# Moving the third convolution tap of the first 24 channel pairs from VectorE to GpSimd, with a new order at the head and the tail

### What is the reference?

```python
def ffn(x, w1, conv_w, conv_b, w2):          # B,S,1024 ; hidden 4096
    h = bit_linear(x, w1)                    # tokens to int8 range, weights to -1,0,1
    h = depthwise_conv1d(h.transpose(0, 2, 1), conv_w, conv_b)   # 3 taps, padding 1
    h = silu(h.transpose(0, 2, 1))
    return bit_linear(h, w2)
x = layernorm(x + attention(x, Wq, Wk, Wv))  # causal, one head of 1024
x = layernorm(x + ffn(x, w1, conv_w, conv_b, w2))
```

### What was edited?

For pairs 0 to 23 VectorE adds only tap 1; GpSimd multiplies the shifted buffer by tap 2 into a scratch tile (`prod`) and adds that to the ring. All who waited for VectorE's last tap now wait, for these pairs, for GpSimd's add. The residual of the last two output tiles is loaded ahead, and VectorE scales, adds and makes their statistics (bn_stats), where ScalarE, an accumulating DMA and ScalarE did it. Four orders change as well: the key casts at the start, P's transposes against the weight pieces, ScalarE's second copy against the norm, and the first unit's token scales, eight tiles earlier.

```diff
+    def taps_done(P):
+        if P < LAG:
+            return S["gT"], 2 * P + 2
+        return S["vT"], taps_before(P + 1)
...
+            def third_tap(P):                                   # GpSimd
+                for c in range(2):
+                    q = 2 * P + c
+                    ch = q % NH
+                    w.wait_ge(S["vT"], taps_before(P) + c + 1)
+                    w.wait_ge(S["gT"], q)
+                    e.tensor_scalar(prod[:, :], hs[P % 2][:, c * 514 + 2:c * 514 + 514],
+                                    convw[:, 3 * ch + 2:3 * ch + 3], None, OP.mult
+                                    ).then_inc(S["gProd"], 1)
+                    w.wait_ge(S["gProd"], q + 1)
+                    e.tensor_tensor(hslot(q), prod[:, :], hslot(q), OP.add).then_inc(S["gT"], 1)
...
             for n in range(STEPS):                              # GpSimd
+                if 0 <= n - 1 < LAG:
+                    third_tap(n - 1)
                 if n + 1 < NPAIR:
                     fill(n + 1)
                 if n < NPAIR:
...
             def pair_out(P):                                    # VectorE
-                w.wait_ge(S["vT"], 4 * (P - 1))
+                if P >= 2:
+                    w.wait_ge(*taps_done(P - 2))
...
             def taps(P):                                        # VectorE
-                for k in (1, 2):
+                for k in (1, 2) if P >= LAG else (1,):
...
-                if t == NTT - 1:
+                if t == NTT - 8:
                     unit_scales(0)
...
+            for k in range(2):                                  # VectorE, behind all steps
+                yt = LAST2 + k
+                o = ob[yt % 4]
...
+                e.scalar_tensor_tensor(
+                    o[:, :], bank(4 + 2 * k, 2), scale2[LASTU % 2][:, 2 + k:3 + k], o[:, :],
+                    OP.mult, OP.add).then_inc(S["vY"], 1)
+                w.wait_ge(S["vY"], 4 * k + 1)
+                e.bn_stats(st12[k][:, 0:6], o[:, 0:512]).then_inc(S["vY"], 1)
+                e.bn_stats(st12[k][:, 6:12], o[:, 512:1024]).then_inc(S["vY"], 1)
+                link("vY", 4 * k + 3, e.bn_aggr(mv[k], st12[k][:, :]))
...
-                if n in (0, 2, 4):
-                    key_cast(5 + n // 2)
+                if n == 6:                                      # ScalarE
+                    for k in range(5, 8):
+                        key_cast(k)
```

More of the change, by code:

```diff
@@ L231, in build_program @@
     junk = at("junk", [128, D], BF16, oE + 14400)
+    prod = at("prod", [128, 512], F32, oE + 14400)
     xq0 = at("xq0", [128, ND * 16], BF16, oL + 32768)
@@ L244, in build_program @@
         "pHead pRing pS pA pMean pSx pF1 pTm pBc pF2 pY pC0 "
-        "vCast aCast vHead vInit vS vL vU vE vT vM vF vQ vSx vTern vMean "
+        "vCast aCast vHead vY vInit vS vL vU vE vT vM vF vQ vSx vTern vMean "
         "aHead aRing aS aN aTap aSilu aSx aSx0 aC0 aSq aMax aYe aY1 aY2 aY aAbs "
-        "gInit gFill gSave gN gM gY").split()
+        "gInit gFill gSave gN gM gY gProd gT").split()
     S = {n: es.enter_context(nc.semaphore(n)) for n in stage_sems}
@@ L267, in build_program @@
     LASTU = NSEQ * NSB - 1
+    LAST2 = NTT - 2
     def evicted(u):
@@ L296, in head_place, with taps_before @@
         return QT[B % 2][:, ce * 512:(ce + 1) * 512]
+    def taps_before(P):
+        return 2 * min(P, LAG) + 4 * max(P - LAG, 0)
+    def taps_done(P):
+        if P < LAG:
+            return S["gT"], 2 * P + 2
+        return S["vT"], taps_before(P + 1)
     def hslot(q):
@@ L384, in _ @@
                     load_piece(0)
+                if len(slot_pieces(t)) == 2:
+                    transpose_p(t)
                 for _u in slot_pieces(t):
@@ L387, in _ @@
                     load_piece(next_piece)
-                transpose_p(t)
+                if len(slot_pieces(t)) < 2:
+                    transpose_p(t)
                 if t >= 2:
@@ L494, in save, with y_residual @@
                 e.tensor_copy(cv[:, c:c + 2, :], hv[:, :, 512:514]).then_inc(S["gSave"], 1)
+            def third_tap(P):
[9 more added lines that the diff above has]
+                    e.tensor_tensor(hslot(q), prod[:, :], hslot(q), OP.add).then_inc(S["gT"], 1)
+            def y_residual(yt):
+                w.wait_ge(*slot("yo", yt - 4))
+                e.dma_start(ob[yt % 4][:, :], d_x2[128 * yt:128 * yt + 128, :]
+                            ).then_inc(slot("ob", yt)[0], 16)
             def y_add(yt):
@@ L546, in _ @@
                         for yt in (m // 4 - 2, m // 4 - 1):
[L547 to L551, removed]
+                            if yt < LAST2:
+                                stage_of(yt)
+                if n == STEPS - 4:
+                    for yt in (LAST2, LAST2 + 1):
+                        y_residual(yt)
+            for k in range(2):
+                w.wait_ge(S["vY"], 4 * k + 4)
+                normal("gN", 3 * (NTT + k), k)
         @block.tensor
@@ L912, in taps @@
                         else:
-                            w.wait_ge(S["vT"], 4 * P + c + 1)
+                            w.wait_ge(S["vT"], taps_before(P) + c + 1)
                         e.scalar_tensor_tensor(
@@ L971, in _ @@
                     maxima(n - 2)
+            w.wait_ge(S["gN"], 3 * NTT)
+            for k in range(2):
+                yt = LAST2 + k
+                o = ob[yt % 4]
+                if k == 0:
+                    w.wait_ge(S["pY"], 2 * LASTU + 2)
+                else:
+                    w.wait_ge(S["pF2"], 2 * 16 * (LASTU + 1))
+                w.wait_ge(*slot("ob", yt))
+                w.wait_ge(S["vF"], 6 * LASTU + 6)
+                e.scalar_tensor_tensor(
[5 more added lines that the diff above has]
+                link("vY", 4 * k + 3, e.bn_aggr(mv[k], st12[k][:, :]))
         @block.scalar
@@ L1068, in _ @@
                 units = before + behind
-                early = 1
-                for u in units[0:early]:
+                for u in units[0:2]:
                     ring_out(u)
@@ L1073, in _ @@
                     x_norm(t - 2)
-                for u in units[early:early + 1]:
-                    ring_out(u)
                 if t < NTT:
@@ L1087, in _ @@
                     x_store(t - 2)
-                for u in units[early + 1:]:
+                for u in units[2:]:
                     ring_out(u)
@@ L1150, in _ @@
                         for yt in (y0, y0 + 1):
-                            y_out(yt)
+                            if yt < LAST2:
+                                y_out(yt)
                 P = n - 1
@@ L1154, in _ @@
                     u, k = divmod(P, NP)
-                    w.wait_ge(S["vT"], 4 * n)
+                    w.wait_ge(*taps_done(P))
                     for c in range(2):
@@ L1175, in _ @@
                         for yt in (m // 4 - 2, m // 4 - 1):
-                            stage_of(yt)
+                            if yt < LAST2:
+                                stage_of(yt)
+            for k in range(2):
+                yt = LAST2 + k
+                w.wait_ge(S["gN"], 3 * (NTT + k) + 3)
+                e.activation(ob[yt % 4][:, :], ob[yt % 4][:, :], AF.Identity, bias=nmr[k],
+                             scale=rstd[k]).then_inc(S["aY"], 1)
+                y_store(yt)
     return nc
```

### What does the profiler show before the change?

How to read it: one execution, slowest core, us unless ns; L and a number is a source line. 1 busy time by engine, 2 the same in 40 slices (tenths; PEclk the granted TensorE clock), 3 DMA queues, 4 the chain that set the end, 5 groups by cost and what they waited for, 6 DMA issues and landing times.

```text
span 2850.5 us, 44925 instructions; the slowest of 8 cores (2842.5 to 2850.5 us)
## 1 busy us (share of the span) xinstructions
PE 2762.7 (97%) x13201; PEld 1273.1 (45%) x13201; DVE 2282.0 (80%) x2909; ACT 1592.6 (56%) x2239; POOL 539.6 (19%) x1050
## 2 busy tenths in 40 slices
PE   7999999999999988999999999999999999999997
PEld 3444444444444433444444444444444444444443
DVE  1554666587687699898998998988989989989880
ACT  2543543332332275666766666666667766667653
POOL 0100100100000011222222322222223223222221
PEclk9999999999999999999999999999999999999998
DMA  9976888786596523546655656566466555565546
GB/s 225 258 198 175 232 242 250 182 237 192 155 256 196 148 59 111 152 141 163 166 159 158 162 151 173 142 173 173 143 159 171 156 159 161 153 174 141 149 137 184
DMA packets 329343, 492.87 MB, mean 173 GB/s; under 512 B 158720, under 2 KB 175360, under 8 KB 320784
## 3 DMA queue, kind: packets, MB, share of 16 engines
q1 hardware_dynamic: 284672, 370.46, 45.1%
q0 software_dynamic: 26000, 52.43, 11.4%
q10 hardware_dynamic: 18432, 67.12, 6.0%
HBM read 381.88 MB, written 92.28 MB: 166 GB/s over the span
## 4 chain that ended last, share of the span: by engine, by line
PE 80%; DVE 8%; issue 5%; ACT 2%; DMA 2%; POOL 1%; SPq 1%; DVEq 0%; ACTq 0%; POOLq 0%
PE ps L720 27%; PE ps L699 25%; PE ps L646 7%; PE ps L628 7%; PE ps L571 6%; PE ps L562 6%; DVE H L914 2%; DVE hs L861 2%; DVE HQ L894 2%; DVE x2b L818 1%; PE ps L577 1%; DMA wst<-wk 0%; ACT H L1160 0%; DMA wst<-wq 0%; DMA stage<-w1t 0%
## 5 line engine op out<-in xcount | busy, mean ns | idle before, releaser
L699 PE MATMUL ps<-XQ,w1r 128*128 128x512 bf16 x4096 | 933.2, 381 | 8.2 <-DVE hs L861 8.0
L720 PE MATMUL ps<-w2r,HQ 128*128 128x512 fp8e4 x4096 | 925.1, 380 | 4.1 <-ACT ob L1021 3.6
L914 DVE SCALAR_TENSOR_TENSOR H<-hs,convw,H 128x512 f32<-128x512 f32 (+1 forms) x1024 | 699.0, 744 | 2.2 <-ACT H L1135 1.3
L699 PEld LDWEIGHTS ps<-XQ,w1r 128*128 128x128 fp8e4 x4096 | 401.1, 98 | 491.7 <-issue 22.0
L720 PEld LDWEIGHTS ps<-w2r,HQ 128*128 128x128 bf16 x4096 | 400.9, 98 | 484.8 <-issue 11.6
L1160 ACT ACTIVATE H<-H,convb 128x512 f32<-128x512 f32 x512 | 340.4, 712 | 338.3 <-DVE H L914 338.1
L861 DVE TENSOR_TENSOR hs<-ps,sxb 128x1024 f32<-128x1024 f32 x256 | 312.0, 1219 | 106.7 <-PE ps L699 103.5
L1135 ACT ACTIVATE H<-hs,convw 128x512 f32<-128x512 f32 x512 | 338.6, 708 | 43.3 <-DVE HQ L897 16.7
L486 POOL COPY hs<-carry 128x4 f32<-128x4 f32 x192 | 172.5, 898 | 960.9 <-DVE H L914 960.9
L997 ACT CAST V<-ps 128x512 bf16<-128x512 f32 x128 | 74.6, 583 | 454.8 <-PE ps L562 454.3
L927 DVE TENSOR_TENSOR macc<-macc,abuf 128x1024 f32<-128x1024 f32 x240 | 292.1, 1217 | 5.1 <-ACT abuf L1170 5.0
(11 more groups left out here) (90 smaller groups left out, 1967.0 us busy)
## 6 DMA issues: line engine op xcount, KB each, us to landing
w2r<-w2q_s SPq DMA_DIRECT2D x512, 256.0 KB, 3.0
w1r<-w1q_s SPq DMA_DIRECT2D x256, 256.0 KB, 2.9
xres<-x SPq DMA_DIRECT2D x64, 512.0 KB, 5.1
stage<-w1t SPq DMA_DIRECT2D x32, 1024.0 KB, 8.3
x_s<-x2b ACTq DMA_DIRECT2D x64, 512.0 KB, 5.3
stage<-w2t SPq DMA_DIRECT2D x32, 1024.0 KB, 7.6
ob<-x_s POOLq DMA_DIRECT2D x64, 512.0 KB, 7.7
y<-ob ACTq DMA_DIRECT2D x64, 512.0 KB, 3.8
```

What stands on the lines that cost most here:

```text
L699: mm = e.matmul(bank(2 * half + c), w1r[k % 8][:, cd * 256 + c * 128:cd * 256 + (c + 1) * 128], XQ[u % 2][:, cd * 512:(cd + 1) * 512], sta ...
L720: mm = e.matmul(bank(4 + 2 * q + h), HQ[:, c * 512 + tok:c * 512 + tok + 128], wc[:, h * 512:(h + 1) * 512], start=(c == 0), stop=(c == NH ...
L914: e.scalar_tensor_tensor(o[:, 0:m], hv[:, c * 514 + k:c * 514 + k + m], convw[:, 3 * ch + k:3 * ch + k + 1], o[:, 0:m], OP.mult, OP.add).t ...
```

### What were the times without the change?

| | us |
|---|---|
| median of 3 runs | 2852.05 |
| lowest | 2851.41 |
| profiled execution, its own time | 2852.13 |
| its span, slowest core | 2850.5 |

### What did the forecast say?

VectorE was taken to bound the first 24 steps, TensorE the rest; 58 us lost in the lead-in less 17 for tail, token scales and orders gave +41, so 2893 us, range 2856 to 2920.

### Did it help?

The kernel now needs 4.6% more time.

| | before | after |
|---|---|---|
| median, us | 2851.73 (4 runs) | 2989.9 (4 runs) |
| lowest, us | 2850.63 | 2972.51 |
| ratio, 95% interval | | 1.0461 [1.0375, 1.0547] |

The kernel became slower by 4.6%.

The account below looks back on a forecast made before the run.

Parts of the forecast that it names:

- the price of GpSimd's operations: In each lead-in step, GpSimd's four operations cost 2.7 us at VectorE's 0.68 us each, or up to one and a half times that.
- the gain from the four orders: At the head and in attention, the changed orders were taken to save perhaps 4 us.
- what limits the lead-in: In the first 24 steps VectorE sets the pace, 4.9 us from start to start, while TensorE's F1 takes 3.6.
- the circle: In the lead-in, eviction, tap 1 and GpSimd's multiply and add for two channels must finish before the eviction after next.
- the maximum on top: In the lead-in step, VectorE's maximum adds 1.1 us, since GpSimd cannot run beside it under the exclusive port lock.
- The sum of the step: Lead-in step: eviction 1.2, tap 1 1.3, maximum 1.1 and GpSimd's four operations, giving 6.7 to 8.1 us.
- the hand-overs: In the lead-in step, passing work between engines raises GpSimd's four operations from 2.7 to 3.1 us.
- the tap: In the lead-in step, VectorE's tap 1 was counted at 1.3 us ahead of GpSimd's operations.
- the tail: After TensorE's end, dropping the accumulating DMA of 6.25 us and two ScalarE passes saves about 9 us.
- the token scales: Making the token scales earlier removes a wait of 4.1 us.
- The strongest way to the other side: GpSimd runs freely beside VectorE at its speed; the lead-in step falls to F1's 3.6 us, ending at about 2806 us.

### Why was the prediction wrong?

The kernel was forecast at 2893 us, slower by 1.4%, with a range up to 2920; it took 2989.9, slower by 4.6%. The direction and the chief mechanism were right; two terms of the sum were not, the price of GpSimd's operations and the gain from the four orders.

**The main cause.** The third tap on GpSimd carries the larger part: with it alone put back on VectorE the kernel took 2881.3 us at the lowest, 91 less than the changed kernel's 2972.51. The order of P's transposes (P: attention's probabilities) ahead of the weight loads carries nearly all the rest: with it alone put back the kernel took 2928.58, 44 less. With both back it took 2838.62, 134 less than the changed one and 0.3% less than before. So the two costs add up, and the rest of the change, taken together, costs nothing.

**Right: what limits the lead-in, and the circle.** The forecast said that VectorE's step of 4.9 us sets the pace of the first 24 pairs (the lead-in, from the begin of the first product, F1, to that of the second, F2), and that GpSimd's tap enters a circle: eviction, tap 1, GpSimd's four operations, the buffer free, the next eviction. The step in the trace is just that: eviction to tap 1.14, tap to multiply 0.91, GpSimd 6.47, hand-over 0.17, in sum 8.7. With a third buffer between eviction and taps, which opens the circle, the step fell to 7.7 and the time by 34 us, to 2938.84.

**Wrong in size: GpSimd's operations.** The forecast took them at one to one and a half times VectorE's 0.68 us, 2.7 to 4.1 for the four. In the step they took 1.92 + 1.26 + 1.56 + 1.26 = 6.0. The multiply by one column per partition, at 1.56 us without contention, is 2.3 times the 0.68 that was taken from VectorE's tap, and the add, at 1.26, 1.9 times. No row of the trace before had GpSimd arithmetic on more than four columns a partition, and the range taken from another engine's rows was kept too narrow. For the add, the Trainium skill ("GPSIMD Engine Reference", section "3.1 Elementwise — side-by-side cycle accounting") has 4497 ns for 2048 elements, 1.96 times VectorE's; the add here, 1.26 us, is 1.7 times the 0.74 that one of VectorE's taps takes from its start to its end (0.68 from one start to the next). For a multiply with a column of scalars that section gives no price.

**Partly wrong: the maximum on top.** The forecast added the maximum's 1.1 us to the circle, since GpSimd's four-column operation had been held up inside it. In the plain step GpSimd's multiply runs beside the maximum, and beside the end of VectorE's tap, and is longer by only 0.36 us (1.92 against 1.56). In the steps that quantize as well, a multiply takes 2.97 us with the maximum inside it, 1.4 more than alone. In the kernel without GpSimd's multiply the add and the maximum nearly took turns, 1.0 us more. So this term was at most 0.4 in most steps and whole in a few.

**The sum of the step, by terms.** In the plain step GpSimd's four operations without contention (5.6) were taken too low by 1.5 to 2.9; the hand-overs (0.6 in place of 0.4) by 0.2. The maximum was taken too high by 0.7, and the tap by 0.4: the sum counts both channels, 1.3, but GpSimd starts behind the first, 0.9 after the tap's start. The step came out at 8.7 where 6.7 to 8.1 was forecast. The steps that quantize went from 7.8 to 12.7; the forecast did not treat them by themselves, and two of them lie behind F2's begin. From F1's begin to F2's it took 79 us more, where 58 had been taken for the lead-in.

**Wrong in sign: the four orders.** The forecast took 4 us as a gain from the orders at the head and in attention and never followed what the moved transposes would hold up. In the changed kernel the load of a weight piece is issued only behind the transposes, which wait for the exponential. In the trace it starts 0.7 us after the second one's issue ends (474.08 and 473.42 us). The load's 6 to 7 us then stood between the exponential of one tile and the attention output, which VectorE's program has only after the rounding of that piece. TensorE waited 28.4 us for that output, and the eight tiles that the change touches took 181.2 us in place of 138.5. With the loads back in front that wait was gone, the eight tiles took 138.6, and F1 began at 971.3 us in place of 1002.5.

**Right, and smaller: the tail and the token scales.** The tail was to lose 9 us; from the last matmul's start to the end it fell from 17.9 to 10.6, 7.3 less. TensorE's wait of 4.1 us for the token scales is gone. With the tap and the load order put back, what is left of the change measured 0.9969 [0.9956, 0.9982] of the time before, 9.4 us less by the lowest times (2848.02 to 2838.62), where the forecast had 17 for tail, token scales and orders together.

**The strongest way to the other side,** GpSimd beside VectorE at VectorE's speed, did not come: even with the circle opened, a pair's work took GpSimd 7.7 us a step, above VectorE's whole step of before (4.9).

### What carries over to other kernels?

Before work moves to an idle engine, price it on that engine in a row or a run of its own; here the idle GpSimd took 6.0 us for the third tap of a pair's two channels, which cost VectorE 1.4, and through two buffers that price came into every step. An order in an issuing queue is no small matter either: ask what a waiting entry keeps behind it, and follow that load to the engine that waits for it in program order. When a change has several parts, one run without each shows which of them pays, and the good part (here the tail) can be kept.

### What did the runs show of the hardware that was not expected?

- On GpSimd a multiply of 128x512 f32 by one scalar per partition (1.56 us without contention) took longer than the add of two such tensors (1.26 us, shortest 1.259, median 1.262 in the changed kernel).
- GpSimd's add and VectorE's maximum, both with two tensors from SBUF, nearly took turns: 3.67 us for two adds with the maximum between them, where the three alone make 3.74, and 1.94 for a maximum that takes 1.22 alone. The Trainium skill ("SBUF — State Buffer", section "SBUF: two separate sides") calls the pair of ports an exclusive lock; this trace agrees. GpSimd's multiply and the same maximum overlapped in the plain step, 1.92 and 1.54 us within 2.1 us of time, where turns would need 1.56 + 1.22 = 2.8; by that rule they should not have, and the measurement decides. In the steps that quantize, the multiply took 2.97 us and the maximum its plain 1.21, as turns would have it. Why the two kinds of step differ is open.
